# Graph network with two layer norms on one core: row statistics over two interleaved rows, and two additions moved from GpSimd to VectorE

## The chip, the cores and the metric

One NeuronCore of a Trainium2 chip runs the whole program. Five engines work side by side, each through its own instructions in order, and wait for each other only by semaphores: TensorE (PE), VectorE (DVE), ScalarE (ACT), GpSimd (POOL) and SyncE (SP, which only issues transfers). The metric is device microseconds from start to end of one execution; less is better.

## The reference

`x` has 100000 rows of 128 floats; 25000 edges have a source, a destination and one of 16 types.

```python
# layer 0: mean per (destination, type), one weight matrix per type
agg = msg_sum / jnp.maximum(cnt, 1.0)[:, None]
out = jnp.einsum('nri,rio->no', agg, W_rel) + x @ W_root + bias
x = _layernorm(x + jax.nn.relu(out))
# layer 1: messages along the edges, then an update of every node
h = jax.nn.relu(concat(x[src], x[dst], edge_attr) @ msg_W1 + msg_b1)
aggregated = segment_sum(h @ msg_W2 + msg_b2, dst)
u = jax.nn.relu(concat(x, aggregated) @ upd_W1 + upd_b1)
y = _layer_norm(x + u @ upd_W2 + upd_b2, ln_gamma, ln_beta)
x = _layernorm(x + y)
```

So each node passes three layer norms, and each end of an edge the first one once more. A layer norm needs mean and variance of each row of 128 numbers.

## The kernel before, in words

The program has four phases, each a loop of rounds that are written out twice per turn of a hardware loop.

- **Phase 1**: the edges by blocks of 256 (98 blocks): gather of end rows, multiplication by type, counts.
- **Phase 2**: 98 rounds. Each takes a group of 512 nodes (four rows per partition, a tile of 128x512) through the dense pass, and one block of edges through the weighted sum into `agg0`.
- **Phase 3**: 98 dense rounds for the other nodes, and in the same rounds the edge messages of layer 1: gather from `agg0`, first layer norm of the edge ends (`e_...`), message, sum into `agg1`.
- **Phase 4**: 49 rounds that redo the nodes with messages and scatter them to the output.

The dense pass is staggered over four rounds: in round b VectorE sums group b (`d_sum`, line 1359) and takes its row statistics (`d_bn1`, `d_aggr1`), ScalarE normalizes group b-1 (`d_norm1`, L1015), TensorE updates it, VectorE adds the residual of group b-2 (`d_add2`, L1386), and multiplies b-3 by gamma (`d_gamma`, L1402). GpSimd then adds beta to the first norm (`d_beta`, L564) and that to the gamma product (`d_residual`, L575), and VectorE takes the third norm's statistics (`d_bn3`, `d_aggr3`, L1419 and L1429). Row statistics are one instruction for each of the four rows, which leaves six numbers, and one merge of these into mean and variance.

What sets the order is the order in which each engine's round is written. On VectorE a round of phase 2 starts with `d_gamma`, and the instruction that releases ScalarE's first norm, `d_shift1` (L1350), follows soon after. In phase 3 the round starts with `equal` (L1303), which waits for TensorE's transposed keys of the round before (`sum_keys`), then `d_gamma`, and `d_shift1`. From there the ring goes on: ScalarE's norm (L1015), TensorE's transposes of its result (L650), the sum over equal keys (L724), the root product (L818), the first update product (L765), the transposes of the edge ends after `e_norm` (L1526), the message products (L849 to L851), and `sum_keys` again.

GpSimd's other work is to prepare indirect transfers (gathers L496, scatters with addition L499); in a round of phase 2 it runs two gathers, `d_residual`, `d_beta`, two scatters, in phase 3 four gathers, the two additions and two scatters.

Of the kernel before, what the change touches and what calls it, by code (L numbers as in the profile page):

```python
# [18 lines left out]
P = 128  # L19
D = 128  # L20
# [5 lines left out]
ALU = mybir.AluOpType  # L26
# [30 lines left out]
def build(nc, A, out):  # L57
# [15 lines left out]
    with ctx:  # L73
# [106 lines left out]
        d_st = sb("d_st", [P, 2, 4, 6])  # L180
        d_mv1 = [sb(f"d_mv1{i}", [P, 4, 2]) for i in range(2)]
        d_mv3 = sb("d_mv3", [P, 4, 2])
# [12 lines left out]
        e_st = sb("e_st", [P, 4, 6])  # L195
        e_mv = [sb(f"e_mv{i}", [P, 4, 2]) for i in range(2)]
# [66 lines left out]
        d_xT_ps, d_xT, d_y_ps, d_s, d_stats1, d_mv1s = (sem(f"d_{n}") for n in ("xT_ps", "xT", "y_ps", "s", "stats1", "mv1s"))  # L263
# [3 lines left out]
        d_r, d_stats3, d_mv3s, d_sd3, d_rs3, d_o = (sem(f"d_{n}") for n in ("r", "stats3", "mv3s", "sd3", "rs3", "o"))  # L267
# [4 lines left out]
        e_xT_ps, e_xT, e_y_ps, e_v, e_s, e_stats, e_mvs = (sem(f"e_{n}") for n in ("xT_ps", "xT", "y_ps", "v", "s", "stats", "mvs"))  # L272
# [205 lines left out]
        def _(pool):  # L478
# [79 lines left out]
            def d_beta(g):  # L558

                if not g.within(0, NG):  # L560
                    return
                pool.wait_ge(d_x1, g.n + 1)
                after(pool, d_r, g.n)
                pool.tensor_tensor(dx1b[:, :, :], dx1[g.slot], beta[:, :].unsqueeze(1).to_broadcast([P, 4, D]),  # L564
                                   ALU.add).then_inc(d_x1b, 1)

            def d_residual(g):

                if not g.within(0, NG):
                    return  # L570
                pool.wait_ge(d_qg, g.n + 1)
                pool.wait_ge(d_x1b, g.n + 1)

                after(pool, d_o, g.n - 1)
                pool.tensor_tensor(dr[g.slot], dq[:, :, :], dx1b[:, :, :], ALU.add).then_inc(d_r, 1)  # L575

            def phase2(b):
                gather_counts(b.back(1))
                if b.within(0, NB):
                    d_residual(b.back(3))  # L580
                    d_beta(b.back(2))
                add_sums(b.back(2), agg0, b.back(2).within(0, NB))
# [15 lines left out]
            def phase3(b):  # L598
                i = b.back(-NB)
                gather_agg0(b)  # L600
                d_residual(i.back(3))
                d_beta(i.back(2))
                add_sums(i.back(3), agg1, b.back(3).within(0, NB))
# [322 lines left out]
        def _(act):  # L926
# [125 lines left out]
            def d_root3(g, last=NG):  # L1052
                if not g.within(0, last):
                    return
                act.wait_ge(d_mv3s, g.n + 1)
                after(act, d_rs3, g.n)
                act.activation(d_small[:, SD3, :], d_mv3[:, :, 1], ACT.Sqrt, bias=eps[:, 0:1]).then_inc(d_sd3, 1)
# [32 lines left out]
            def e_root(b):  # L1090
                if not b.within(0, NB):
                    return
                act.wait_ge(e_mvs, b.n + 1)
                after(act, e_rs, b.n)
                act.activation(e_small[:, 0, :], e_mv[b.slot][:, :, 1], ACT.Sqrt, bias=eps[:, 0:1]).then_inc(e_sd, 1)
# [82 lines left out]
        def _(dve):  # L1178
# [165 lines left out]
            def d_shift1(g):  # L1344

                if not g.within(0, NG):
                    return
                dve.wait_ge(d_rs1, g.n + 1)
                after(dve, d_x1, g.n)
                stt(out=d_small[:, NM1, :], in0=d_mv1[g.slot][:, :, 0], scalar=-1.0, in1=d_small[:, RS1, :],  # L1350
                    op0=ALU.mult, op1=ALU.mult).then_inc(d_nm1, 1)
# [8 lines left out]

            def d_bn1(g):
                if not g.within(0, NG):
                    return
                dve.wait_ge(d_s, g.n + 1)
                after(dve, d_mv1s, g.n)
                for t in range(4):
                    ins = dve.bn_stats(d_st[:, 0, t, :], ds[g.slot][:, t, :])
                ins.then_inc(d_stats1, 1)

            def d_aggr1(g):  # L1370
                if not g.within(0, NG):
                    return
                dve.wait_ge(d_stats1, g.n + 1)
                after(dve, d_nm1, g.n - 1)
                apart(dve)
                for t in range(4):
                    ins = dve.bn_aggr(d_mv1[g.slot][:, t, :], d_st[:, 0, t, :])
                ins.then_inc(d_mv1s, 1)
# [26 lines left out]

            def q_residual(g):

                dve.wait_ge(d_qg, g.n + 1)
                dve.wait_ge(d_x1b, g.n + 1)
                after(dve, d_o, g.n - 1)  # L1410
                tt(dr[g.slot], dq[:, :, :], dx1b[:, :, :], ALU.add).then_inc(d_r, 1)

            def d_bn3(g, last=NG):
                if not g.within(0, last):
                    return
                dve.wait_ge(d_r, g.n + 1)
                after(dve, d_mv3s, g.n)
                for t in range(4):
                    ins = dve.bn_stats(d_st[:, 1, t, :], dr[g.slot][:, t, :])  # L1419
                ins.then_inc(d_stats3, 1)  # L1420

            def d_aggr3(g, last=NG):
                if not g.within(0, last):
                    return
                dve.wait_ge(d_stats3, g.n + 1)
                after(dve, d_nm3, g.n)
                apart(dve)
                for t in range(4):
                    ins = dve.bn_aggr(d_mv3[:, t, :], d_st[:, 1, t, :])  # L1429
                ins.then_inc(d_mv3s, 1)  # L1430
# [8 lines left out]
            def d_shift3(g, last=NG):  # L1439

                if not g.within(0, last):
                    return
                dve.wait_ge(d_rs3, g.n + 1)
                stt(out=d_small[:, NM3, :], in0=d_mv3[:, :, 0], scalar=-1.0, in1=d_small[:, RS3, :],  # L1444
                    op0=ALU.mult, op1=ALU.mult).then_inc(d_nm3, 1)

            def phase2(b):
                n = b.back(1)
                valid, dense = n.within(0, NB), b.within(0, NB)
                if dense:  # L1450
                    d_gamma(b.back(3))
                    d_inverse1(b.back(1))
                stage_sum(n, n, valid)
                if dense:
                    d_shift1(b.back(1))
                    d_add2(b.back(2))
                equal(n, valid)
                at_least_1(n)
                if dense:
                    d_bn3(b.back(3))  # L1460
                invert(n)
                if dense:
                    d_aggr3(b.back(3))
                    d_sum(b)
                stage2(b)
                if dense:
                    d_inverse3(b.back(3))
                weigh(n)
                if dense:
                    d_bn1(b)  # L1470
                    d_shift3(b.back(3))
                    d_aggr1(b)
                    d_inverse2(b.back(2))
# [42 lines left out]
            def e_norm(b):  # L1516
# [8 lines left out]
                for t in range(4):  # L1525
                    ins = ts(ex1[b.slot][:, t, :], es[b.slot][:, t, :], e_mv[b.slot][:, t, 0:1], e_small[:, 1, t:t + 1],  # L1526
                             ALU.subtract, ALU.mult)
# [16 lines left out]
            def e_bn(b):  # L1544
# [3 lines left out]
                after(dve, e_mvs, b.n)  # L1548
                for t in range(4):
                    ins = dve.bn_stats(e_st[:, t, :], es[b.slot][:, t, :])  # L1550
                ins.then_inc(e_stats, 1)

            def e_aggr(b):
                if not b.within(0, NB):
                    return
                dve.wait_ge(e_stats, b.n + 1)
                after(dve, e_x1, b.n - 1)
                apart(dve)
                for t in range(4):
                    ins = dve.bn_aggr(e_mv[b.slot][:, t, :], e_st[:, t, :])  # L1560
                ins.then_inc(e_mvs, 1)

            def phase3(b):
# [4 lines left out]
                d_inverse1(i.back(1))  # L1568
                stage_sum(m.back(-NB), m, m.within(0, NB))
# [4 lines left out]
                e_aggr(b.back(1))  # L1574
# [3 lines left out]
                d_aggr3(i.back(3))  # L1578
# [3 lines left out]
                d_aggr1(i)  # L1582
# [54 lines left out]
            def phase4(k):  # L1637
# [5 lines left out]
                if k.back(3).within(0, NQ):  # L1643
                    d_aggr3(g.back(3), last)
# [39 lines left out]
```

## Time and profile before

| | |
|---|---|
| median of three runs | 3607.02 us (3606.91 to 3609.7) |
| profiled execution, first to last instruction (span) | 3606.2 us |
| what the median has beside the span | 0.8 us |
| busy over the span | PE 79%, DVE 77%, ACT 60%, POOL 80% |
| mean granted TensorE clock | 0.931 |

The profiled execution has no time of its own in the list beside its span; the three timed runs are other executions. Shares over the whole span mix four phases with different limits, so the rows below are taken by phase. Stretches that lie within a phase: 1050 to 1850 us (phase 2), 1950 to 2950 us (phase 3), 3100 to 3550 us (phase 4).

### The profile page before, as it was taken

The numbers are of one execution on the slowest core, as the hardware profiler recorded it, in microseconds if no ns is written. First come the engines' busy times: TensorE is split into PE (matmuls) and PEld (weight loads), VectorE is DVE, ScalarE is ACT, GpSimd is POOL, SyncE is SP. The second block draws the span as 40 slices with busy tenths as digits, with TensorE's granted clock in tenths as the row PEclk, the third lists the DMA queues.
The fourth block names the chain that finished last, engine by engine and source line by source line (L and its number), as shares of the span: only waits on it lengthen the run. The fifth ranks groups of instructions, "written<-read, shape, count | busy, mean of one in ns | idle before, by whom it ended". The sixth has DMA issues, their size and how long they took to land.

```text
span 3606.2 us, 81464 instructions
## 1 busy us (share of the span) xinstructions
PE 2866.8 (79%) x18579; PEld 2260.9 (63%) x18579; DVE 2789.1 (77%) x12277; ACT 2180.6 (60%) x6813; POOL 2879.6 (80%) x2367
## 2 busy tenths in 40 slices
PE   4888888888877777778778888988898886666664
PEld 4888888888755555555556666766676665333332
DVE  4877777777778999998978888888888886556565
ACT  2333333333267777777768888887888786444443
POOL 4888888888678888888877888888888886677776
PEclk9999999999989999998989999999999998777777
DMA  6555555555523333333334444544454453122221
GB/s 186 171 160 169 162 166 164 164 167 162 146 62 73 73 73 73 73 73 73 73 70 124 122 120 127 127 122 119 127 128 118 123 127 89 55 69 69 74 70 55
DMA packets 345967, 405.55 MB, mean 112 GB/s; under 512 B 83328, under 2 KB 223258, under 8 KB 345924
## 3 DMA queue, kind: packets, MB, share of 16 engines
q1 hardware_dynamic: 217348, 304.48, 25.4%
q0 software_dynamic: 128576, 100.60, 18.0%
q8 instruction: 15, 0.25, 0.0%
q14 instruction: 28, 0.23, 0.0%
HBM read 169.10 MB, written 238.24 MB: 113 GB/s over the span
## 4 chain that ended last, share of the span: by engine, by line
POOL 30%; issue 29%; DVE 14%; PE 13%; DMA 8%; ACT 4%; POOLq 1%; DVEq 1%; ACTq 0%; SPq 0%
POOL streams L496 12%; DVE streams L1241 6%; POOL agg L499 5%; PE bank L688 5%; POOL streams L575 4%; DMA xs<-in_x,idx 4%; POOL count L499 3%; POOL out L621 2%; PE bank L650 2%; DMA agg<-put,pidx 2%; PE bank L765 2%; DVE d_st L1419 2%; PE bank L777 2%; ACT d_junk L1046 1%; POOL xs L496 1%
## 5 line engine op out<-in xcount | busy, mean ns | idle before, releaser
L688 PE MATMUL bank<-w_rel,streams 128*128 128x128 f32 x6272 | 719.5, 276 | 0.0
L499 POOL DMA_INDIRECT agg<-put,pidx x392 | 627.4, 1600 | 109.0 <-issue 90.0
L688 PEld LDWEIGHTS bank<-w_rel,streams 128*128 128x128 f32 x6272 | 711.5, 193 | 0.0
L1241 DVE SCALAR_TENSOR_TENSOR streams<-cols 128x256 f32<-128x256 f32 x1568 | 544.4, 419 | 190.8 <-PE bank L688 171.7
L650 PE MATMUL bank<-ident,streams 128*128 128x128 f32 (+1 forms) x2752 | 455.1, 293 | 210.6 <-DVE streams L1526 87.3
L650 PEld LDWEIGHTS bank<-ident,streams 128*128 128x128 f32 (+1 forms) x2752 | 309.1, 146 | 392.9 <-DVE streams L1526 165.8
L496 POOL DMA_INDIRECT streams<-agg,idx x392 | 398.0, 1015 | 121.5 <-issue 118.4
L765 PE MATMUL bank<-dx1T,u 128*128 128x512 f32 x490 | 334.5, 770 | 200.7 <-ACT dx1T L928 192.3
L966 ACT ACTIVATE same<-dq,one 128x256 bf16<-128x256 f32 x196 | 98.0, 500 | 557.3 <-DMA count<-cnt_new,put_cnt 557.3
L1070 ACT ACTIVATE streams<-streams,d_small 128x128 f32<-128x128 f32 x980 | 402.4, 482 | 38.4 <-DVE d_small L1444 32.5
L499 POOL DMA_INDIRECT count<-cnt_new,put_cnt x196 | 327.6, 1672 | 69.2 <-issue 32.0
L1419 DVE BATCH_NORM_STATS2 d_st<-streams 128x6 f32<-128x128 f32 x980 | 212.0, 277 | 202.4 <-POOL streams L575 202.3
L1015 ACT ACTIVATE streams<-streams,d_small 128x128 f32<-128x128 f32 x784 | 321.4, 481 | 39.9 <-DVE d_small L1350 39.7
L777 PE MATMUL bank<-u2c,duT 128*128 128x128 f32 x1960 | 291.2, 295 | 42.5 <-ACT duT L1038 39.3
L777 PEld LDWEIGHTS bank<-u2c,duT 128*128 128x128 f32 x1960 | 260.2, 207 | 72.9 <-ACT duT L1038 55.0
L496 POOL DMA_INDIRECT xs<-in_x,idx x196 | 225.9, 1152 | 93.3 <-issue 53.4
L1402 DVE SCALAR_TENSOR_TENSOR dq<-dt,d_small,gamma 128x128 f32<-128x128 f32 x980 | 278.7, 346 | 19.7 <-DVE d_small L1393 17.8
L1046 ACT ACTIVATE d_junk<-dt 128x128 bf16<-128x128 f32 x980 | 286.9, 296 | 2.6 <-DVE dt L1386 2.6
L564 POOL TENSOR_TENSOR dx1b<-streams,beta 128x512 f32<-128x512 f32 x196 | 248.9, 1270 | 28.9
L724 PEld LDWEIGHTS bank<-val,eq 128*128 128x128 f32 x1568 | 227.4, 216 | 63.9 <-issue 63.8
L496 POOL DMA_INDIRECT streams<-agg,qidx x196 | 205.7, 1049 | 77.0 <-issue 57.3
L575 POOL TENSOR_TENSOR streams<-dq,dx1b 128x512 f32<-128x512 f32 x196 | 250.6, 1278 | 15.3 <-DVE dq L1402 10.8
(134 smaller groups left out, 6392.5 us busy)
## 6 DMA issues: line engine op xcount, KB each, us to landing
agg<-zeros SPq DMA_DIRECT2D x394, 256.0 KB
streams<-in_x SPq DMA_DIRECT2D x196, 256.0 KB, 3.4
out<-streams SPq DMA_DIRECT2D x196, 256.0 KB
xs_kept<-xs SPq DMA_DIRECT2D x98, 128.0 KB
xd_kept<-xd SPq DMA_DIRECT2D x98, 128.0 KB, 1.7
streams<-xs_kept SPq DMA_DIRECT2D x98, 128.0 KB, 3.5
streams<-xd_kept SPq DMA_DIRECT2D x98, 128.0 KB, 3.6
y_all<-in_edge_attr SPq DMA_DIRECT2D x98, 128.0 KB, 3.3
```

The lines of the kernel that those rows point to most:

```text
L496: pool.indirect_dma_start(dst, None, table, bass.IndirectOffsetOnAxis(at, 0)).then_inc(s, 16)
L499: pool.indirect_dma_start(table, bass.IndirectOffsetOnAxis(at, 0), src, None, compute_op=ALU.add).then_inc(s, 16)
L575: pool.tensor_tensor(dr[g.slot], dq[:, :, :], dx1b[:, :, :], ALU.add).then_inc(d_r, 1)
L650: return pe.transpose(ps, rows_, ident[0:n, 0:n])
L688: mm = pe.matmul(y_ps[b.slot][:, j * D:j * D + D], masked[b.slot][:, r, j * P:j * P + P], w_rel[:, r, :], start=(r == 0), stop=(r == R - 1))
L765: mm = pe.matmul(dU_ps[:, :], u1[:, 0, :], dx1T[:, :], start=True, stop=not agg)
L777: pe.matmul(dV_ps[:, t * D:t * D + D], duT[g.slot][:, t * P:t * P + P], u2c[:, :], start=(t == 0), stop=False, skip_group_check=True)
L1015: ins = act.activation(dx1[g.slot][:, t, :], ds[g.slot][:, t, :], ACT.Identity, bias=d_small[:, NM1, t:t + 1], scale=d_small[:, RS1, t:t + 1])
L1046: ins = act.activation(d_junk[:, t, :], dt[:, t, :], ACT.Square, accum_out=d_small[:, SS2, t:t + 1])
L1070: ins = act.activation(do[g.slot][:, t, :], dr[g.slot][:, t, :], ACT.Identity, bias=d_small[:, NM3, t:t + 1], scale=d_small[:, RS3, t:t + 1])
L1241: ins = stt(out=masked[b.slot][:, r, :], in0=cols[b.slot][:, 0:2 * P], scalar=float(r), in1=cols[b.slot][:, 2 * P:4 * P], op0=ALU.is_equal ...
L1419: ins = dve.bn_stats(d_st[:, 1, t, :], dr[g.slot][:, t, :])
```

## The change

Statistics: the merge is gone. One instruction now runs over two rows, read element by element in turn (row, other row, row, ...), because the instruction keeps separate sums for even and odd positions; its six numbers are then two sets of count, mean and sum of squared deviations. The square root on ScalarE divides by 128 through its scale. A set of four rows takes two instructions over 256 elements in place of four over 128 and four merges. This holds for all statistics in phases 2 to 4.

Additions: `d_residual` and `d_beta` run on VectorE in phases 2 and 3, right behind `d_gamma` and `d_inverse1` and ahead of `stage_sum` and `d_shift1`. Phase 4 had them on VectorE before (`q_residual`, `q_beta`, L1411 and L1635).

```diff
+            def two_rows(mv, rows_):
+                for k in range(2):
+                    ins = dve.bn_stats(mv[:, 2 * k:2 * k + 2, :].rearrange("p t k -> p (t k)"),
+                                       rows_[:, 2 * k:2 * k + 2, :].rearrange("p t d -> p d t"))
+                return ins
...
             def d_bn1(g):
...
-                after(dve, d_mv1s, g.n)
-                for t in range(4):
-                    ins = dve.bn_stats(d_st[:, 0, t, :], ds[g.slot][:, t, :])
-                ins.then_inc(d_stats1, 1)
-            def d_aggr1(g):
...
-                    ins = dve.bn_aggr(d_mv1[g.slot][:, t, :], d_st[:, 0, t, :])
-                ins.then_inc(d_mv1s, 1)
+                two_rows(d_mv1[g.slot], ds[g.slot]).then_inc(d_mv1s, 1)
...
-                act.activation(d_small[:, SD1, :], d_mv1[g.slot][:, :, 1], ACT.Sqrt, bias=eps[:, 0:1]).then_inc(d_sd1, 1)
+                act.activation(d_small[:, SD1, :], d_mv1[g.slot][:, :, SQUARES], ACT.Sqrt, bias=eps[:, 0:1], scale=1.0 / D).then_inc(d_sd1, 1)
...
-                pool.tensor_tensor(dr[g.slot], dq[:, :, :], dx1b[:, :, :], ALU.add).then_inc(d_r, 1)
+                dve.tensor_tensor(dr[g.slot], dq[:, :, :], dx1b[:, :, :], ALU.add).then_inc(d_r, 1)
...
             def phase3(b):
...
                 d_gamma(i.back(3))
                 d_inverse1(i.back(1))
+                d_residual(i.back(3))
+                d_beta(i.back(2))
                 stage_sum(m.back(-NB), m, m.within(0, NB))
                 d_shift1(i.back(1))
                 stage3(b.back(-1))
                 e_bn(b.back(1))
                 d_add2(i.back(2))
-                e_aggr(b.back(1))
                 d_bn3(i.back(3))
                 d_sum(i)
                 e_scale(b.back(1))
-                d_aggr3(i.back(3))
                 e_norm(b.back(1))
                 d_bn1(i)
                 d_inverse3(i.back(3))
-                d_aggr1(i)
```

On VectorE, a round of phase 3 from `equal` to the edge statistics stood like this before (`streams` holds all double-buffered row tiles):

```order
L1303 TENSOR_SCALAR eq<-bank,pkey 128x256 x2
L1402 SCALAR_TENSOR_TENSOR dq<-dt,d_small,gamma 128x128 x4
L1342 RECIPROCAL d_small<-d_small 128x4
L1294 COPY pkey<-keys 128x2
L1295 COPY pidx<-index 128x2
L1350 SCALAR_TENSOR_TENSOR d_small<-d_mv,d_small 128x4
L1507 COPY idx<-index 128x10
L1550 BN_STATS e_st<-streams 128x6 x4
```

With the change (line numbers of the new program, some 25 lower; its `d_shift1` is L1325):

```order
L1278 TENSOR_SCALAR eq<-bank,pkey 128x256 x2
L1372 SCALAR_TENSOR_TENSOR dq<-dt,d_small,gamma 128x128 x4
L1317 RECIPROCAL d_small<-d_small 128x4
L1393 TENSOR_TENSOR streams<-dq,dx1b 128x512
L1382 TENSOR_TENSOR dx1b<-streams,beta 128x512
L1269 COPY pkey<-keys 128x2
```

The two additions now stand between gamma and `d_shift1`, on which ScalarE's norm waits.

On GpSimd, a round of phase 2 was this before:

```order
L496 DMA cnt<-count,idx 128x1 x2
L575 TENSOR_TENSOR streams<-dq,dx1b 128x512
L564 TENSOR_TENSOR dx1b<-streams,beta 128x512
L499 DMA agg<-put,pidx 100864x128 x2
```

and is this with the change:

```order
L495 DMA cnt<-count,idx 128x1 x2
L498 DMA agg<-put,pidx 100864x128 x2
```

Only the indirect transfers stay there.

## Rows read from the trace of the kernel before

**Rows 1.** Busy time of each engine within phases 2, 3 and 4.

```profile
core 0: us, PE busy (x) PEld busy (x) DVE busy (x) ACT busy (x) POOL busy (x), PEclk, DMA share, GB/s
...
1050.00:1850.00 800.00, 620.20 (x3361) 438.14 (x3360) 728.25 (x3100) 624.54 (x2032) 689.24 (x533) 0.91 0.35 73
1950.00:2950.00 1000.00, 896.09 (x5842) 693.12 (x5840) 817.40 (x4028) 807.15 (x2485) 841.16 (x687) 1.00 0.49 124
3100.00:3550.00 450.00, 286.22 (x980) 159.60 (x978) 271.76 (x1188) 213.42 (x718) 346.69 (x340) 0.75 0.24 69
```

**Rows 2.** VectorE by line, 1050 to 1850 us: busy us, mean ns | idle before.

```profile
L1295 DVE COPY pidx<-index 128x2 int32 x89 | 84.3, 947 | 0.0
...
L1350 DVE SCALAR_TENSOR_TENSOR d_small<-d_mv,d_small 128x4 f32<-128x4 f32 x89 | 41.0, 461 | 0.0
```

**Rows 3.** Timeline of a round of phase 2: start us, duration us, instruction.

```profile
1400.01 1.14 DVE L1402 SCALAR_TENSOR_TENSOR dq<-dt,d_small,gamma 128x128 f32<-128x128 f32 x4 [0.40 <-DVE d_small L1393]
...
1401.60 1.90 DVE L1350 SCALAR_TENSOR_TENSOR d_small<-d_mv,d_small 128x4 f32<-128x4 f32 x1
...
1402.19 1.28 POOL L575 TENSOR_TENSOR streams<-dq,dx1b 128x512 f32<-128x512 f32 x1
...
1404.87 0.86 DVE L1419 BATCH_NORM_STATS2 d_st<-streams 128x6 f32<-128x128 f32 x4
...
1405.91 0.38 DVE L1429 BATCH_NORM_AGGREGATE d_mv<-d_st 128x2 f32<-128x6 f32 x4
1406.21 0.68 DVE L1359 SCALAR_TENSOR_TENSOR streams<-bank,streams 128x512 f32<-128x512 f32 x1
...
1408.71 0.18 DVE L1393 RECIPROCAL d_small<-d_small 128x4 f32<-128x4 f32 x1
...
1408.92 1.14 DVE L1402 SCALAR_TENSOR_TENSOR dq<-dt,d_small,gamma 128x128 f32<-128x128 f32 x4
```

**Rows 4.** VectorE by line, 1950 to 2950 us.

```profile
L1419 DVE BATCH_NORM_STATS2 d_st<-streams 128x6 f32<-128x128 f32 x344 | 75.0, 281 | 168.1 <-POOL streams L575 168.1
...
L1295 DVE COPY pidx<-index 128x2 int32 x86 | 21.9, 254 | 0.0
```

**Rows 5.** VectorE by line and shape, whole span: two instructions over 392 elements.

```profile
L1197 DVE COPY keys<-bank 128x392 f32<-128x392 f32 x2 | 1.6, 856 | 1.7 <-PE bank L650 1.7
...
L1212 DVE TENSOR_TENSOR to_dump<-dump,keys 128x392 f32<-128x392 f32 x1 | 0.6, 568 | 0.0
```

**Rows 6.** Timeline of phase 4, where VectorE already does both additions.

```profile
3300.11 1.14 DVE L1402 SCALAR_TENSOR_TENSOR dq<-dt,d_small,gamma 128x128 f32<-128x128 f32 x4
...
3301.28 0.69 DVE L1411 TENSOR_TENSOR streams<-dq,dx1b 128x512 f32<-128x512 f32 x1
...
3302.08 0.69 DVE L1635 TENSOR_TENSOR dx1b<-streams,beta 128x512 f32<-128x512 f32 x1
```

**Rows 7.** Timeline of a round of phase 3, the ring from `equal` to `equal`.

```profile
2406.61 0.87 DVE L1303 TENSOR_SCALAR eq<-bank,pkey 128x256 f32<-128x256 f32 x2
...
2408.65 0.20 DVE L1350 SCALAR_TENSOR_TENSOR d_small<-d_mv,d_small 128x4 f32<-128x4 f32 x1
...
2409.05 1.64 ACT L1015 ACTIVATE streams<-streams,d_small 128x128 f32<-128x128 f32 x4
...
2410.91 0.66 PE L650 MATMUL bank<-ident,streams 128*128 128x128 f32 x4
...
2415.54 0.66 PE L650 MATMUL bank<-ident,streams 128*128 128x128 f32 x4 [0.82 <-DVE streams L1526]
...
2417.33 0.38 PE L650 MATMUL bank<-ident,pkey 128*128 128x128 f32 x2
...
2418.18 0.87 DVE L1303 TENSOR_SCALAR eq<-bank,pkey 128x256 f32<-128x256 f32 x2
```

**Rows 8.** What GpSimd waited for, 1950 to 2950 us: total, times, longest.

```profile
POOL streams L496 <- issue: 105.0, 344, 0.3
```

**Rows 9.** GpSimd by line, 3100 to 3550 us.

```profile
L496 POOL DMA_INDIRECT streams<-agg,qidx x171 | 180.6, 1056 | 52.1 <-issue 50.6 <-ACT streams L1070 1.5
```

More of the change, by code:

```diff
@@ L179, in build @@
         duT = [sb(f"duT{i}", [P, 4 * P]) for i in range(2)]
-        d_st = sb("d_st", [P, 2, 4, 6])
-        d_mv1 = [sb(f"d_mv1{i}", [P, 4, 2]) for i in range(2)]
-        d_mv3 = sb("d_mv3", [P, 4, 2])
+        MEAN, SQUARES = 1, 2
+        d_mv1 = [sb(f"d_mv1{i}", [P, 4, 3]) for i in range(2)]
+        d_mv3 = sb("d_mv3", [P, 4, 3])
         d_small = sb("d_small", [P, 9, 4])
@@ L194, in build @@
         hT = [flat(y_all[:, 18 + 2 * i:20 + 2 * i, :]) for i in range(2)]
-        e_st = sb("e_st", [P, 4, 6])
-        e_mv = [sb(f"e_mv{i}", [P, 4, 2]) for i in range(2)]
+        e_mv = [sb(f"e_mv{i}", [P, 4, 3]) for i in range(2)]
         e_small = sb("e_small", [P, 2, 4])
@@ L266, in build @@
         d_x1b, d_qg, d_nm3 = sem("d_x1b"), sem("d_qg"), sem("d_nm3")
-        d_r, d_stats3, d_mv3s, d_sd3, d_rs3, d_o = (sem(f"d_{n}") for n in ("r", "stats3", "mv3s", "sd3", "rs3", "o"))
+        d_r, d_mv3s, d_sd3, d_rs3, d_o = (sem(f"d_{n}") for n in ("r", "mv3s", "sd3", "rs3", "o"))
         d_stored = sems("d_stored")
@@ L1056, in d_root3 @@
                 after(act, d_rs3, g.n)
-                act.activation(d_small[:, SD3, :], d_mv3[:, :, 1], ACT.Sqrt, bias=eps[:, 0:1]).then_inc(d_sd3, 1)
+                act.activation(d_small[:, SD3, :], d_mv3[:, :, SQUARES], ACT.Sqrt, bias=eps[:, 0:1], scale=1.0 / D).then_inc(d_sd3, 1)
             def d_norm3(g, last=NG):
@@ L1094, in e_root @@
                 after(act, e_rs, b.n)
-                act.activation(e_small[:, 0, :], e_mv[b.slot][:, :, 1], ACT.Sqrt, bias=eps[:, 0:1]).then_inc(e_sd, 1)
+                act.activation(e_small[:, 0, :], e_mv[b.slot][:, :, SQUARES], ACT.Sqrt, bias=eps[:, 0:1], scale=1.0 / D).then_inc(e_sd, 1)
             def e_copy_xT(b):
@@ L1349, in d_shift1 @@
                 after(dve, d_x1, g.n)
-                stt(out=d_small[:, NM1, :], in0=d_mv1[g.slot][:, :, 0], scalar=-1.0, in1=d_small[:, RS1, :],
+                stt(out=d_small[:, NM1, :], in0=d_mv1[g.slot][:, :, MEAN], scalar=-1.0, in1=d_small[:, RS1, :],
                     op0=ALU.mult, op1=ALU.mult).then_inc(d_nm1, 1)
@@ L1404, in d_gamma, with d_beta, d_residual @@
                 ins.then_inc(d_qg, 1)
+            def d_beta(g):
+                if not g.within(0, NG):
+                    return
+                dve.wait_ge(d_x1, g.n + 1)
+                after(dve, d_r, g.n)
+                dve.tensor_tensor(dx1b[:, :, :], dx1[g.slot], beta[:, :].unsqueeze(1).to_broadcast([P, 4, D]),
+                                   ALU.add).then_inc(d_x1b, 1)
+            def d_residual(g):
+                if not g.within(0, NG):
+                    return
+                dve.wait_ge(d_qg, g.n + 1)
+                dve.wait_ge(d_x1b, g.n + 1)
+                after(dve, d_o, g.n - 1)
+                dve.tensor_tensor(dr[g.slot], dq[:, :, :], dx1b[:, :, :], ALU.add).then_inc(d_r, 1)
             def q_residual(g):
@@ L1416, in d_bn3 @@
                 dve.wait_ge(d_r, g.n + 1)
[L1417 to L1425, printed above, removed]
                 after(dve, d_nm3, g.n)
[L1427 to L1430, printed above, removed]
+                two_rows(d_mv3, dr[g.slot]).then_inc(d_mv3s, 1)
             def d_inverse3(g, last=NG):
@@ L1443, in d_shift3 @@
                 dve.wait_ge(d_rs3, g.n + 1)
-                stt(out=d_small[:, NM3, :], in0=d_mv3[:, :, 0], scalar=-1.0, in1=d_small[:, RS3, :],
+                stt(out=d_small[:, NM3, :], in0=d_mv3[:, :, MEAN], scalar=-1.0, in1=d_small[:, RS3, :],
                     op0=ALU.mult, op1=ALU.mult).then_inc(d_nm3, 1)
@@ L1547, in e_bn @@
                 dve.wait_ge(e_s, b.n + 1)
[L1548 to L1556, printed above, removed]
                 after(dve, e_x1, b.n - 1)
[L1558 to L1561, printed above, removed]
+                two_rows(e_mv[b.slot], es[b.slot]).then_inc(e_mvs, 1)
             def phase3(b):
```

35 lines of the change are left out of this document (5 added, 30 removed).

## The prediction

> **What bounds the kernel now.** I first cut the span by phases [rows 1], because the page's shares mix them. A round's length is a stretch divided by the count of an instruction that runs once in it: in phase 2, 800 us over 89 copies of L1295 [rows 1, 2] are 8.99 us; in phase 3, 1000 us over 86 [rows 1, 4] are 11.63 us; in phase 4, 450 us over 171 gathers in fours [rows 1, 9] are 10.5 us.
>
> Phase 2: VectorE is busy for 728 of 800 us [rows 1], the fullest engine; GpSimd follows with 689, but VectorE does not wait for it by semaphore there. It is held by it in another way. In the round of rows 3 the tiny L1350 (4 elements) takes 1.90 us from 1401.60 to 1403.50, and GpSimd's addition L575 ends at 1403.47. The same shows in the means: the two-element copy L1295 takes 947 ns and L1350 461 ns [rows 2], since in each round one of the small instructions there meets L575. In phase 3, where they meet only gathers being prepared, L1295 takes 254 ns [rows 4]. So I read the long ones as GpSimd's addition keeping VectorE from starting, some 1.7 us a round.
>
> Phase 3: GpSimd is busy for 841 of 1000 us [rows 1] and another 105 us stand ahead of its gathers with nothing awaited but issue [rows 8]; with the like gaps ahead of its scatters it never rests. VectorE waits for its addition L575 for 168.1 us, 1.95 us a round [rows 4]. TensorE is busy for 896 of 1000, at a granted clock of 1.00 [rows 1].
>
> Phase 4: a gather takes 1056 ns and 0.3 us of issue [rows 9], the scatters about the same; eight of them fill the 10.5 us. VectorE has 272 of 450 us to do [rows 1].
>
> **The additions.** Phase 4 already does this pair on VectorE: from the end of gamma (3300.11 + 1.14 = 3301.25) to the end of L1635 (3302.77) are 1.52 us [rows 6], with the wait of the second on the first in it. GpSimd loses two additions a round, of 1.28 us in rows 3.
>
> In phase 2 the stretch from gamma's start to the end of L1350 is 3.49 us now [rows 3]. After: gamma 1.14, the pair 1.52, then two copies and L1350 at some 0.1 us each, 2.95 in all. That saves 0.54 us: the pair costs 1.2 us more than the pauses that it fills, and the hold of 1.75 goes.
>
> **The statistics.** Four instructions over 128 elements take 0.86 us [rows 3], the last of them 0.28 [rows 4], so they follow each other by 0.19 us. An element costs about 1 ns (692 ns for 512 in rows 6 against 568 for 392 in rows 5), so one over 256 contiguous elements would take 0.33 us to the next one's start. But the two rows lie 512 bytes apart and are read in turn, and no row of this trace shows such a read. The nearest is L1197, which writes every element 32 bytes behind the last: 856 ns for 392 elements, against 568 for L1212, which writes them side by side [rows 5]. That is 0.73 ns more an element (part of it may be that L1197 reads PSUM), or 0.19 us for 256. Ends: nothing, 0.33 us; twice the time per element, 0.59 us. I take the row: 0.52 us.
>
> A set occupies VectorE for 1.34 us now, from L1419's start to L1359's [rows 3]; two instructions take 0.65, 1.04 or 1.19 us. The first set of a phase 2 round saves 0.69, 0.30 or 0.15 us; in the second, where another small instruction already fills the pause ahead of the merge, I take 0.1 less.
>
> On this the Trainium skill speaks (Advanced Engine Details and Errata, section Memory Cachelines): SBUF is read in 16-byte lines, and without a second access to the same line its latency isn't hidden, so that a read that changes line at every element is slower. The page gives no size; if that were one more cycle an element, the sum would be that of the second case below, and by the row alone it is the first. Nothing in this trace reads that way, so the page can't be held against a row here.
>
> **The sum.** Phase 2: 0.54 + 0.30 + 0.20 = 1.04 us a round on VectorE. Not all of it arrives: with a round of 7.95 us, ScalarE (624.5/89 = 7.0 us) and TensorE (7.0 us, at a clock of 0.91) [rows 1] are nearly full too, and L1393, which ends VectorE's round, needs ScalarE's square root of the same round. I take 0.2 off: 0.82 us, and over 98 rounds 80 us.
>
> Phase 3: by busy time the gain looks large. VectorE's round without its wait is 11.63 - 1.95 = 9.68 us; it gains the pair less the overlap of a reciprocal (1.45) and loses 3 x 0.25: 10.4. GpSimd falls by 2.55 to about 9.1. TensorE has 10.4. But the pair was put ahead of L1350, and L1350 is a link of a ring [rows 7]. `equal` starts at 2406.61; L1350 ends 2.24 us later; ScalarE's norm runs 1.64; TensorE's transposes start at 2410.91 and, through four products, the transposes of 2415.54 and three message products, `sum_keys` ends at 2417.71; only then can the next `equal` run. Now this ring has slack: 0.47 us before `equal`, 0.82 us where TensorE waits for `e_norm` (L1526), and 0.27 us between norm and transposes (0.22 us from 2410.69 to 2410.91 and the rest ahead of the norm, less a handover). With 11.57 us from `equal` to `equal`, the ring itself needs 10.0. The pair adds 1.45: 11.45. So GpSimd's wait goes, and the ring takes its place: 11.63 to 11.45, 0.17 us with rounding, 17 us over 98 rounds.
>
> Phase 4 stays with GpSimd's preparation; the saved merges only lengthen VectorE's waits. Phase 1 is untouched. The transition into phase 3 and ScalarE's extra scale I cost at nothing.
>
> Together 97 us from 3606.2 + 0.8, which is the median as well: **3510 us**.
>
> **The rivals.**
>
> 1. *The interleaved read takes twice the time an element.* Phase 2 saves 0.54 + 0.15 + 0.05 = 0.74 us, less 0.12 for the other engines, 0.62; phase 3 has VectorE at 10.9 us beside a ring of 11.45, I take 0.13: 61 + 13 = 74 us, 3533 us. The difference of the two rows leaves this open.
> 2. *It costs nothing extra.* VectorE would save 1.8 us in phase 2, but ScalarE and TensorE stop it at about 7.8 us: 1.2 us, with 0.2 in phase 3 137 us, 3470 us. L1197 speaks against it.
> 3. *The ring of phase 3 does not close* (the norm is not held by L1350 as I read it). Then TensorE's 10.4 us and some 0.3 of waits bound it: 0.93 us a round, with phase 2 some 171 us, 3436 us. Against it: the norm starts 0.2 us after L1350's end [rows 7].
> 4. *Slower by the read.* At three times the time an element each instruction is 0.27 us dearer than in rival 1: four of them make phase 2 0.45 us slower than now, and six put VectorE's phase 3 round at 12.5 us, 0.9 more than now: 44 + 85 us, 3736 us. It turns at about 0.77 us for one statistics instruction of 256 elements (0.69 to the next start). Nothing in the trace is that slow an element.
> 5. *Slower by the hold.* If preparing transfers holds VectorE as the addition does, the 1.75 us stay and phase 2 pays 1.21 - 0.5 = 0.71 us a round: 70 - 17 = 53 us, 3660 us. Against it: the hold ended with L575 in rows 3, and the 254 ns of rows 4.
>
> **How the numbers follow.** The forecast has 0.35, rival 1 0.27, rival 2 0.18, rival 3 0.05, rival 4 0.06, rival 5 0.04, and a read between rivals 1 and 4 with no change 0.05. Within 0.2% (7 us) a measurement could not tell a change. Faster is the sum of the first four, 0.85; same 0.05; slower 0.10. The range runs from 3455, below rival 2, to 3590, which takes in rival 1 with waits that I did not see; it leaves out rivals 3 to 5 and the unchanged case, 0.20.
>
> **What would show it.** Right: no L1350 or L1295 above 0.3 us in phase 2; statistics near 0.57 us of duration and 0.52 us apart; phase 2 rounds near 8.2 us; in phase 3 no wait of VectorE for GpSimd, but one of `equal` for TensorE, TensorE no longer waiting for `e_norm` but for ScalarE's norm, rounds near 11.45. Phase 4 unchanged at 10.5. Wrong: statistics above 0.69 us apart, long small instructions that end with a gather, or phase 3 rounds under 11.

## The result, and the profile after

The changed kernel takes 3573.85 us (median of four runs, 3567.18 to 3578.08) beside 3608.36 us for the kernel before on the same chip: a ratio of 0.9904 [0.9888, 0.992]. That is 34.5 us faster, where 97 were forecast. The time lies within the range that was given, but not for the reasons given, as the phases show.

I cut both spans at the starts of `d_sum` (L1359 before, L1334 after), which runs once a round:

```
stretch                          before             after              difference
phase 2, 96 rounds          867.5 us (9.04 each)  763.9 us (7.96 each)   -103.6
into phase 3                 56.1                  53.7                    -2.4
phase 3, 94 rounds         1097.4   (11.67)      1176.2   (12.51)         +78.8
rest (phase 4 and the end)  586.0                 583.5                    -2.5
```

With 0.1 us at the start the differences are 29.8 us of gain, and so are the two spans (3606.2 and 3576.3, to 0.1). Phase 2 won more than the 80 us forecast; phase 3, which was to win 17 us, lost 79.

The windows of the changed kernel, by phase (columns as in [rows 1], slightly other stretches):

```profile
core 0: us, PE busy (x) PEld busy (x) DVE busy (x) ACT busy (x) POOL busy (x), PEclk, DMA share, GB/s
1050.00:1700.00 650.00, 525.09 (x3106) 366.21 (x3106) 568.38 (x2045) 580.75 (x1876) 427.73 (x327) 1.00 0.38 83
1950.00:2900.00 950.00, 812.39 (x5133) 646.63 (x5132) 760.02 (x2343) 706.95 (x2196) 564.44 (x453) 0.96 0.46 115
3100.00:3500.00 400.00, 256.67 (x874) 143.88 (x874) 223.35 (x836) 189.88 (x637) 307.65 (x304) 0.73 0.23 70
```

In phase 3 no engine is full any more: VectorE 80%, TensorE 86% (90% before, [rows 1]), GpSimd 59% (84% before). Everything waits for something else, which is how a ring looks. In phase 2 VectorE (87%) and ScalarE (89%) are about equal.

VectorE by line in phase 2, 1050 to 1800 us (as [rows 2]):

```profile
L1339 DVE BATCH_NORM_STATS2 d_mv<-streams 128x6 f32<-128x256 f32 x368 | 138.8, 418 | 0.0
...
L1363 DVE RECIPROCAL d_small<-d_small 128x4 f32<-128x4 f32 x92 | 16.4, 178 | 66.2 <-ACT d_small L1025 66.2
...
L1270 DVE COPY pidx<-index 128x2 int32 (+1 forms) x91 | 14.6, 161 | 0.0
L1325 DVE SCALAR_TENSOR_TENSOR d_small<-d_mv,d_small 128x4 f32<-128x4 f32 x92 | 14.3, 155 | 0.0
```

The copy of two elements takes 161 ns and L1325 155, where they took 947 and 461 [rows 2]: the hold, which was no semaphore wait, is gone with GpSimd's additions. A statistics instruction takes 418 ns. The reciprocal waits for ScalarE's square root, 66.2/92 = 0.72 us a round. Before, the same wait (of L1393 for L1050) was 4.3 us in all from 1050 to 1850 us; it is the stop that the prediction put into phase 2's sum. The granted clock of this phase is 1.00, where it was 0.91 [rows 1].

The same in one round of phase 2, the timeline of VectorE (as [rows 3]):

```profile
1401.16 0.69 DVE L1393 TENSOR_TENSOR streams<-dq,dx1b 128x512 f32<-128x512 f32 x1
1401.95 0.69 DVE L1382 TENSOR_TENSOR dx1b<-streams,beta 128x512 f32<-128x512 f32 x1
...
1402.70 0.15 DVE L1325 SCALAR_TENSOR_TENSOR d_small<-d_mv,d_small 128x4 f32<-128x4 f32 x1
...
1404.23 0.75 DVE L1339 BATCH_NORM_STATS2 d_mv<-streams 128x6 f32<-128x256 f32 x2
...
1404.96 0.67 DVE L1334 SCALAR_TENSOR_TENSOR streams<-bank,streams 128x512 f32<-128x512 f32 x1
...
1407.64 0.18 DVE L1363 RECIPROCAL d_small<-d_small 128x4 f32<-128x4 f32 x1 [0.81 <-ACT d_small L1025]
```

A set of statistics now lasts from 1404.23 to the start of `d_sum` (L1334) at 1404.96, 0.73 us, where it lasted 1.34 to the same place [rows 3]. Two instructions end 0.75 us after the first one's start at 418 ns each, so the second starts 0.33 us behind the first.

Phase 3, what was waited for between 1950 and 2900 us (total, times, longest):

```profile
POOL agg L498 <- ACT put L903: 270.8, 76, 4.9
...
ACT streams L990 <- DVE d_small L1325: 143.8, 76, 2.8
PE bank L625 <- ACT streams L990: 137.6, 76, 2.7
...
DVE eq L1278 <- PE bank L625: 61.2, 75, 2.2
...
DVE pkey L1269 <- DMA agg<-put,pidx: 44.1, 37, 1.5
```

VectorE's wait for GpSimd's addition (168.1 us in [rows 4]) is gone. In its place the waits go round: ScalarE's norm waits for VectorE's L1325, TensorE's transposes (L625) for the norm, `equal` (L1278) for TensorE. The last row is the one that the prediction didn't have: in 37 of 75 rounds the key copy L1269, the first instruction of `stage_sum`, waits for a DMA, the scatters of the round before. L1325 stands behind it.

One such round on the timeline, between one `equal` and the next:

```profile
2400.79 1.06 PE L793 MATMUL bank<-w_root,y_all 128*128 128x128 f32 x8
...
2404.32 1.90 POOL L498 DMA_INDIRECT agg<-put,pidx  x1 [0.30 <-DVE streams L1513]
...
2405.21 0.88 DVE L1278 TENSOR_SCALAR eq<-bank,pkey 128x256 f32<-128x256 f32 x2 [0.46 <-PE bank L625]
...
2409.90 0.17 DVE L1269 COPY pkey<-keys 128x2 f32 x1 [1.25 <-DMA agg<-put,pidx]
...
2410.34 1.65 ACT L990 ACTIVATE streams<-streams,d_small 128x128 f32<-128x128 f32 x4 [2.53 <-DVE d_small L1325]
...
2412.04 0.66 PE L625 MATMUL bank<-ident,streams 128*128 128x128 f32 x4 [2.41 <-ACT streams L990]
...
2413.59 1.92 PE L793 MATMUL bank<-w_root,y_all 128*128 128x128 f32 x8
2413.92 0.38 ACT L903 ACTIVATE put<-bank 128x256 f32<-128x256 f32 x1 [0.51 <-PE bank L699]
...
2419.51 0.88 DVE L1278 TENSOR_SCALAR eq<-bank,pkey 128x256 f32<-128x256 f32 x2 [1.97 <-PE bank L625]
```

And the chain of waits over the same stretch (start us, us, what):

```profile
2393.72 0.09 DVE eq L1278
...
2404.32 5.44 DMA agg<-put,pidx
2409.90 0.09 DVE pkey L1269
2410.15 0.17 DVE d_small L1325
```

From 2393.72 to 2405.21 a round takes 11.49 us; the next, to 2419.51, takes 14.30, one of the longest. The chain passes through the DMA: the second scatter is issued at 2404.32 and landed 5.44 us later; the key copy waits 1.25 us for it, L1325 starts 4.94 us behind `equal` (2.04 before, [rows 7]), TensorE waits 2.41 us for the norm, and its eight products of L793 then take 1.92 us where they took 1.06 a round earlier, behind a wait of 1.29 us. While the slow ones run the granted clock is 0.50, the lower of TensorE's two levels (1.2 instead of 2.4 GHz; same columns as above):

```profile
2413.60:2415.50 1.90, 1.90 (x10) 1.68 (x9) 1.60 (x7) 1.58 (x10) 0.27 (x1) 0.50 0.00 0
```

All rounds fall into these two kinds. Measured from `equal` to `equal` on the timeline between 1950 and 2900 us, the 38 rounds in which the copy doesn't wait take 11.55 us on average, and the 36 in which it waits 13.67 (12.31 to 14.56).

Phase 4 is as before: GpSimd is busy for 307.65 of 400 us, 77%, as with 346.69 of 450 [rows 1].

### The profile page after: what moved, and what is told of

It is laid out like the page before. It is cut to its first block, busy times and chain, and to the rows that moved or that the text cites. A ratio compares the mean times of both kernels' runs of the same rounds, so it can differ in the third digit from the quotient of the medians.

```text
span 3576.3 us, 77598 instructions
## 1 busy us (share of the span) xinstructions
PE 2841.9 (79%) x18579; PEld 2262.1 (63%) x18579; DVE 2693.3 (75%) x9435; ACT 2181.1 (61%) x6813; POOL 2400.9 (67%) x1975
## 4 chain that ended last, share of the span: by engine, by line
PE 21%; issue 17%; ACT 17%; DMA 16%; DVE 14%; POOL 11%; DVEq 1%; SPq 1%; ACTq 1%; POOLq 0%
DMA agg<-put,pidx 10%; ACT streams L990 7%; ACT d_junk L1021 6%; DVE streams L1216 6%; PE bank L625 6%; POOL count L498 5%; PE bank L663 4%; DMA xs<-in_x,idx 4%; PE bank L699 3%; POOL out L596 3%; POOL streams L495 2%; PE bank L752 2%; DVE dq L1372 2%; PE bank L740 2%; DVE streams L1393 1%
## 5 line engine op out<-in xcount | busy, mean ns | idle before, releaser
L498 POOL DMA_INDIRECT agg<-put,pidx x392 | 655.5, 1672 | 591.9 <-ACT put L903 512.5
L625 PE MATMUL bank<-ident,streams 128*128 128x128 f32 (+1 forms) x2752 | 452.3, 293 | 294.5 <-ACT streams L990 195.8
L625 PEld LDWEIGHTS bank<-ident,streams 128*128 128x128 f32 (+1 forms) x2752 | 318.7, 146 | 455.7 <-ACT streams L990 256.0
L495 POOL DMA_INDIRECT streams<-agg,idx x392 | 390.4, 996 | 129.3 <-issue 118.6
L740 PE MATMUL bank<-dx1T,u 128*128 128x512 f32 x490 | 319.7, 738 | 170.0 <-ACT dx1T L903 170.0
L1339 DVE BATCH_NORM_STATS2 d_mv<-streams 128x6 f32<-128x256 f32 x882 | 332.4, 418 | 0.1
L752 PE MATMUL bank<-u2c,duT 128*128 128x128 f32 x1960 | 282.7, 289 | 30.6 <-ACT duT L1013 25.9
L752 PEld LDWEIGHTS bank<-u2c,duT 128*128 128x128 f32 x1960 | 246.6, 198 | 66.8 <-ACT duT L1013 49.0
L495 POOL DMA_INDIRECT cnt<-count,idx x196 | 199.0, 1016 | 80.2 <-issue 62.1
L699 PEld LDWEIGHTS bank<-val,eq 128*128 128x128 f32 x1568 | 212.4, 203 | 52.4 <-issue 51.0
L596 POOL DMA_INDIRECT out<-streams,oidx x196 | 195.4, 997 | 68.4 <-issue 52.4
```

The lines of the kernel that those rows point to most:

```text
L495: pool.indirect_dma_start(dst, None, table, bass.IndirectOffsetOnAxis(at, 0)).then_inc(s, 16)
L498: pool.indirect_dma_start(table, bass.IndirectOffsetOnAxis(at, 0), src, None, compute_op=ALU.add).then_inc(s, 16)
L625: return pe.transpose(ps, rows_, ident[0:n, 0:n])
L740: mm = pe.matmul(dU_ps[:, :], u1[:, 0, :], dx1T[:, :], start=True, stop=not agg)
L752: pe.matmul(dV_ps[:, t * D:t * D + D], duT[g.slot][:, t * P:t * P + P], u2c[:, :], start=(t == 0), stop=False, skip_group_check=True)
L1339: ins = dve.bn_stats(mv[:, 2 * k:2 * k + 2, :].rearrange("p t k -> p (t k)"), rows_[:, 2 * k:2 * k + 2, :].rearrange("p t d -> p d t"))
```

## The experiments

**Theory.** Phase 3 became slower because L1325, a link of the ring, stands behind two things: the two additions, and a key copy that waits for the scatter's landing. This wait closes a second branch of the ring: norm, transposes, the sum over equal keys (L699), which stands behind them in TensorE's order, `put`, scatters, landing, next key copy, next L1325, next norm. **Rivals:** VectorE's load by itself (the pair costs 1.4 us of VectorE wherever it stands); TensorE's lower clock alone; the interleaved read of the statistics.

The runs below change the changed kernel except where said otherwise. The order behind `d_inverse1` in phase 3 is `d_residual`, `d_beta`, `stage_sum`, `d_shift1` there.

**L1325 ahead of both** (e1)

```diff
                 d_inverse1(i.back(1))
+                d_shift1(i.back(1))
                 d_residual(i.back(3))
                 d_beta(i.back(2))
                 stage_sum(m.back(-NB), m, m.within(0, NB))
-                d_shift1(i.back(1))
```

> The changed kernel with one instruction moved in phase 3 alone: d_shift1, which releases ScalarE's first norm, stands ahead of the two additions and of the key copies instead of behind them. Theory (ring and landing): the additions hold the norm, the norm holds TensorE and the sum over keys, that holds the scatter, and the scatter's landing holds the next round's key copies and with them the norm again; TensorE's long wait then costs it clock. With the norm released early, phase 3 rounds fall from 12.6 to 10.7 to 11.0 us, no wait of the key copy for a scatter, clock 1.00, whole time 3395 to 3430 us. Rival (load): phase 3 is slower because VectorE has more to do or because GpSimd no longer paces it; order doesn't matter and the time stays within 10 us of 3574.

Measured: 3359.78 us, ratio 0.9304 [0.9272, 0.9337]; phase 3 has 10.18 us a round, phase 2 stays at 7.96. It is faster than the 3395 to 3430 us expected. Its window in phase 3:

```profile
1950.00:2700.00 750.00, 750.00 (x5005) 596.90 (x5005) 722.44 (x2285) 691.29 (x2138) 547.80 (x443) 1.00 0.57 142
```

TensorE is busy without a gap. One round on the timeline:

```profile
2405.05 0.87 DVE L1278 TENSOR_SCALAR eq<-bank,pkey 128x256 f32<-128x256 f32 x2
2407.12 0.16 DVE L1325 SCALAR_TENSOR_TENSOR d_small<-d_mv,d_small 128x4 f32<-128x4 f32 x1
2407.44 1.64 ACT L990 ACTIVATE streams<-streams,d_small 128x128 f32<-128x128 f32 x4
2408.65 0.16 DVE L1269 COPY pkey<-keys 128x2 f32 x1
```

L1325 starts 2.07 us behind `equal`, as before [rows 7]; the key copy follows 1.5 us later and waits for nothing. VectorE does exactly the same work as in the changed kernel, so the rival of its load is refuted: with the same instructions a round takes 2.33 us less. The place of one instruction of 160 ns is worth 214 us.

**Only the keys behind L1325** (e2), the pair still ahead

```diff
                 d_beta(i.back(2))
+                d_shift1(i.back(1))
                 stage_sum(m.back(-NB), m, m.within(0, NB))
-                d_shift1(i.back(1))
```

> The changed kernel with the two key copies of phase 3 put behind d_shift1; the additions stay ahead of it. Theory (ring and landing): the wait for the scatter no longer stands ahead of the norm, the additions still do: every round is like the short ones now, 11.4 us, clock 1.00, time about 3465 us. If the additions alone made the loss, rounds stay near 12.6 and the time at 3574; rival (load) expects 3574 as well.

Measured: 3465.3 us, 0.9611 [0.9577, 0.9644]; 11.32 us a round, granted clock 1.00. The mean is the predicted one, and from `equal` to `equal` every round between 1950 and 2750 us lies near it, at 11.15 to 11.78 us. (From `d_sum` to `d_sum` the same rounds alternate between about 9.95 and 12.6 us, because `d_sum` stands behind the copy, which still waits in half of them.) The wait, 1950 to 2700 us:

```profile
DVE pkey L1269 <- DMA agg<-put,pidx: 37.2, 33, 1.4
```

It now stands behind L1325, so that the norm isn't held by it.

**Only the pair behind L1325** (e8), the keys still ahead

```diff
-                d_residual(i.back(3))
-                d_beta(i.back(2))
                 stage_sum(m.back(-NB), m, m.within(0, NB))
                 d_shift1(i.back(1))
+                d_residual(i.back(3))
+                d_beta(i.back(2))
```

> The changed kernel with the two additions of phase 3 put behind the key copies and d_shift1, so that the key copies, with their wait for the scatter, are what stands ahead of the norm: the fourth of four orders (changed kernel: additions and keys ahead, 12.51 us a round in phase 3; keys behind: 11.32; both behind: 10.18). If the landing makes a ring of its own, whoever delays it: sum over keys and copy some 6 us into the round, two scatters of 1.6 us with issue, 3.5 to 5.4 us from the second's start to landing, then the key copy 1.9 us into the next round: 10.9 to 11.5 us a round, 3430 to 3490 us. If the landing is only late because the additions delayed the norm ahead of it: 10.2 us a round and 3360 us, as with both behind.

Measured: 3401.45 us, 0.9425 [0.9388, 0.9461]; 10.68 us a round, under the 10.9 to 11.5 expected. The copy waits in nearly every round, for 0.6 us at most:

```profile
DVE pkey L1269 <- DMA agg<-put,pidx: 31.6, 70, 0.6
```

So the landing wait holds the norm without the pair too. But it comes about in another way than in the changed kernel. Here the copy comes early, since the pair no longer stands ahead of it. A round of e8, second scatter and copy, and then the same two of the kernel before:

```profile
2401.05 1.58 POOL L498 DMA_INDIRECT agg<-put,pidx  x1 [0.30 <-issue]
2404.64 0.17 DVE L1269 COPY pkey<-keys 128x2 f32 x1 [0.56 <-DMA agg<-put,pidx]
```

```profile
2404.38 1.56 POOL L499 DMA_INDIRECT agg<-put,pidx  x1 [0.30 <-issue]
2408.53 0.31 DVE L1294 COPY pkey<-keys 128x2 f32 x1
```

In e8 the copy starts 3.36 to 3.65 us behind the scatter, in all 75 rounds between 1950 and 2750 us, and has waited for its landing. Before, it started 3.95 to 4.17 us behind it (81 rounds to 2900 us) and waited for nothing, so the landing took no longer than that. In the changed kernel's long round above the copy would have come 4.33 us behind the scatter (2409.90 - 1.25 - 2404.32) and met no wait, had the landing been as short; but it took 5.44 us, and in the 35 waiting rounds to 2850 us the copy starts 5.16 to 5.82 us behind the scatter. So in the changed kernel it is the landing itself that is late. This goes with the pair ahead of L1325: second scatters are prepared in 1.56 to 1.60 us in every such round of before, e1 and e8, and in 1.88 to 1.91 in the waiting rounds of the changed kernel and of e2 (1.83 to 1.93 in the other rounds of the changed kernel, so the preparation alone doesn't tell the two apart). Why was not tried. In the last part of the landing shown, 2407.00 to 2409.80 us, the DMA share is 1.06, with loads and stores of SyncE under way; that these hold it up is not shown.

The three runs and the changed kernel make a table of phase 3 rounds by what stands ahead of L1325:

```
                     keys behind      keys ahead
pair behind          10.18 (e1)       10.68 (e8)
pair ahead           11.32 (e2)       12.51 (changed kernel)
```

The pair ahead costs 1.14 us, the keys ahead 0.50, both 2.33: 0.69 more than the sum of the two. Neither ring alone is as long as the round of the changed kernel.

**TensorE kept working while it waits for the norm** (e5)

```diff
-            def d_transpose_x1(g):
+            def d_transpose_x1(g, filler=0):
...
+                if filler:
+                    pe.wait_ge(d_xT, g.n + 2 if g.back(-1).within(0, NG) else g.n + 1)
+                    for t in range(filler):
+                        transpose(dT_ps[:, (t % 4) * P:(t % 4) * P + P], ident[:, :])
...
-                d_transpose_x1(i.back(1))
+                d_transpose_x1(i.back(1), 8)
```

> The changed kernel with eight transposes of the identity (some 1.3 us) added on TensorE in phase 3, into the PSUM bank that the first norm's transposes fill next, ahead of the wait for that norm. They change no result and fill a wait. Theory (the wait for the scatter costs twice, once itself and once by the clock that TensorE loses in its long wait): the clock stays at 1.00, the 1.6 us of slowed products in a long round go, long rounds near 12.7 instead of 14.3 from equal to equal, about 0.7 us a round on average, 3500 to 3520 us. Rival (the clock is a by-product and the round is set by the landing alone): 3570 us or, with the added work, more.

Measured: 3548.48 us, 0.9847 [0.9815, 0.9878]; 12.18 us a round. A round in which the copy waits (2417.40 to 2429.94 us from `equal` to `equal`), with the fillers, from the timeline; then the phase's window and the copy's wait:

```profile
2421.77 1.09 PE L625 MATMUL bank<-ident 128*128 128x128 f32 x8
...
2424.04 0.66 PE L625 MATMUL bank<-ident,streams 128*128 128x128 f32 x4 [1.18 <-ACT streams L994]
...
2425.43 1.06 PE L797 MATMUL bank<-w_root,y_all 128*128 128x128 f32 x8
```

```profile
1950.00:2900.00 950.00, 883.98 (x5930) 707.24 (x5930) 787.79 (x2420) 728.16 (x2264) 580.39 (x469) 1.00 0.49 119
```

```profile
DVE pkey L1273 <- DMA agg<-put,pidx: 47.4, 43, 1.4
```

With more work on TensorE the kernel is 25 us faster than the changed one: the clock is 1.00 instead of 0.96 and the products after the wait take 1.06 us again. The rounds in which the copy waits take 12.69 us on average, near the 12.7 expected, where they took 13.67: 41 of 43 lie at 12.9 or below, in the changed kernel 12 of 36. The sum expected 0.7 us a round because it started from 14.3, one of the longest. What comes off is 0.33 us of the mean round. The ring and its landing wait remain, so the clock adds to the loss and isn't its cause. Taken off, 0.69 - 0.33 = 0.36 us of the table's surplus is left, which I put down to the longer landing; no run separates it.

**Statistics only** (e3) and **additions only** (e4, the kernel before with the two additions on VectorE at the same places)

```diff
             def phase2(b):
...
+                    d_residual(b.back(3))
+                    d_beta(b.back(2))
...
             def phase3(b):
...
+                d_residual(i.back(3))
+                d_beta(i.back(2))
```

These four lines stand in GpSimd's functions in e3, where they were before; in e4 they stand in VectorE's, where the change puts them, and the statistics are those of before.

> The statistics over two rows, with both additions back on GpSimd where they were before. Theory: phase 2 keeps the hold of 1.7 us on VectorE's small instructions and has GpSimd nearly full (8.8 us of work a round), phase 3 stays at GpSimd's 11.6 us: 3585 to 3605 us. Rival (the statistics bring the gain of phase 2 by themselves): phase 2 at 8.2 us a round, 3525 us.

> The kernel before with both additions on VectorE, in the places of the changed kernel, and the old statistics with their merge. Theory (ring and landing): phase 2 gains the 0.54 us of its front part, 8.4 to 8.5 us a round; phase 3 pays ring and landing as the changed kernel does, 12.6 to 12.9 us; together 3645 to 3665 us, slower than before. Rival (the loss of phase 3 belongs to the new statistics): phase 3 at 11.5, 3550 us.

Measured: e3 3590.68 us, 0.9937 [0.9916, 0.9959]; e4 3627.02 us, 1.0056 [1.0029, 1.0083], slower than before. By phases:

```
                  phase 2 round   phase 3 round
before                9.04            11.67
statistics (e3)       9.04            11.56
additions (e4)        8.53            12.39
both                  7.96            12.51
```

With the statistics alone, VectorE keeps the hold in phase 2, and in phase 3 the wait for GpSimd's addition (lines of phase 2, then waits of 1950 to 2900 us):

```profile
L1294 DVE COPY pidx<-index 128x2 int32 x72 | 71.4, 991 | 0.0
```

```profile
DVE d_mv L1363 <- POOL streams L574: 221.8, 83, 2.9
```

With the additions alone, the hold is gone and phase 3 has the landing wait already:

```profile
L1271 DVE COPY pidx<-index 128x2 int32 x77 | 12.4, 161 | 0.0
```

```profile
DVE pkey L1270 <- DMA agg<-put,pidx: 45.9, 39, 1.4
```

So the loss of phase 3 belongs to the additions; e4 took a little less than the 3645 to 3665 us expected. In phase 2 the statistics are worth nothing by themselves, but 0.57 us once the additions have left GpSimd. What GpSimd waited for in phase 2 says why, first before (1050 to 1850 us), then in e3 (1050 to 1700 us):

```profile
POOL cnt L496 <- issue: 47.5, 155, 0.5
POOL agg L499 <- issue: 37.4, 164, 0.3
```

```profile
POOL cnt L495 <- issue: 41.4, 136, 0.3
POOL agg L498 <- issue: 30.0, 130, 0.3
```

GpSimd is busy for 689 of 800 us before [rows 1] and for 556 of 650 in e3. The rest are short gaps ahead of each instruction, most of them with nothing awaited but issue; only 10.0 us before and 9.2 us in e3 are put down to another engine. So GpSimd never rests in phase 2 either, with six instructions and their gaps filling the round, and as long as it keeps the additions the round can't fall below about 9 us, whatever VectorE saves. With the additions gone GpSimd does wait, in the changed kernel 142.6 us for `put` from 1050 to 1700 us. In the same step the granted clock of phase 2 goes from 0.91 to 1.00; how much of e4's 0.51 us is the clock, how much GpSimd and how much the hold was not separated.

**The same statistics over rows side by side** (e7), so that nothing is read in turn

```diff
-                                       rows_[:, 2 * k:2 * k + 2, :].rearrange("p t d -> p d t"))
+                                       rows_[:, 2 * k:2 * k + 2, :].rearrange("p t d -> p (t d)"))
```

> The changed kernel with each statistics instruction reading its two rows one behind the other instead of element by element in turn; what it leaves is then the statistics of two mixed halves, so the output is not the reference's. If the interleaved read costs nothing, an instruction takes the same 418 ns and the time stays at 3574 within 10 us; if it costs what I put into the sum (0.19 us each), it takes 230 ns.

Measured: 3580.52 us, 0.9922 [0.9895, 0.9949], as fast as the changed kernel within the intervals. VectorE by line from 1050 to 1750 us in e7, where the changed kernel has 418 ns for the same 352 instructions:

```profile
L1339 DVE BATCH_NORM_STATS2 d_mv<-streams 128x6 f32<-128x256 f32 x352 | 131.7, 417 | 0.0
```

The order of the read costs nothing.

**L1325 first in phase 2 as well** (e6, e1 with one more line)

```diff
                     d_inverse1(b.back(1))
+                    d_shift1(b.back(1))
                     d_residual(b.back(3))
                     d_beta(b.back(2))
                 stage_sum(n, n, valid)
                 if dense:
-                    d_shift1(b.back(1))
                     d_add2(b.back(2))
```

> The kernel of e1 with d_shift1 ahead of the additions in phase 2 as well. Theory: phase 2 is held by the loop from gamma through the third norm's statistics and ScalarE's two square roots back to VectorE's L1363, in which d_shift1 has no part: rounds stay at 7.9 to 8.0 us and the time within 10 us of e1 (3360). Rival (the first norm's ring bounds phase 2 as it does phase 3): rounds fall to 7.5, 3315 us.

Measured: 3357.73 us, 0.9309 [0.9275, 0.9343], with 7.93 us a round in phase 2 and 10.18 in phase 3: no difference from e1. In phase 2 an earlier release of the norm changes nothing. These two are the best versions run: 214 to 216 us faster than the change as made.

## Why the prediction was wrong

**The step that failed** is phase 3's: "GpSimd's wait goes, and the ring takes its place: 11.63 to 11.45". Its first half holds: GpSimd's wait is gone. The ring that I followed holds as well; rounds without a landing wait are as long as it said (11.55 us on average). What failed is that I took this ring for the only one. I put the pair ahead of L1350 and saw the 1.45 us that it adds there, but never asked what else stands between: `stage_sum`, whose first copy may not run until the scatters of the round before have landed. I put this wait at nothing without looking at it. In phase 3 of the trace of before it is not among VectorE's waits, but in phase 2 it is, for the same copy (1050 to 1850 us, the view of [rows 2]):

```profile
L1294 DVE COPY pkey<-keys 128x2 f32 x88 | 46.6, 530 | 17.0 <-DMA agg<-put,pidx 15.8
```

With the pair ahead the landing takes 5.2 to 5.8 us up to the copy in about half of the rounds of phase 3, where it took at most 4.17 before; in these rounds the copy waits, and with it L1325 and the norm. Moving both things behind L1325 removes the whole loss (e1), and moving only the copies takes the wait out of the norm's way (e2). The round is 12.51 us, 1.06 more than forecast, some 100 us over the phase. Of it e5 puts 0.33 us on the lower clock after TensorE's waits, which I hadn't priced either.

**Misread in phase 2:** what bounds it. The prediction has VectorE as the fullest engine and GpSimd behind it with 689 of 800 us, without the gaps ahead of its transfers, which it did count in phase 3. With them GpSimd was full in phase 2 as well, and VectorE's savings alone could not have shortened the round: e3 has the saving of the statistics and stays at 9.04 us. The change took GpSimd's load off in the same step; only so could what VectorE saves arrive.

**Mis-sized, in the other direction:** the statistics. I took 0.52 us from one start to the next, from L1197's surplus in [rows 5]; it is 0.33 us, what rival 2 said. L1197 writes with a stride and reads PSUM; neither tells of a strided read in SBUF, and e7 shows that this read costs nothing. The Trainium skill's rule on reads that change line at every element (Advanced Engine Details and Errata, section Memory Cachelines) shows no effect here: 418 against 417 ns. Phase 2 therefore won 1.08 us a round instead of 0.82. Rival 2 named 1.2 and its cause of the stop, ScalarE, is what the wait of 66.2 us shows.

**Right:** the hold by GpSimd's additions and its end (161 and 155 ns; e3 keeps it, e4 loses it); the pair at 0.69 us each; the front part's saving of 0.54 us in size (e4 gives 9.04 - 8.53 = 0.51, with GpSimd's relief and a higher clock in it); phase 4 unchanged; scaling and transition at nothing to speak of. Rivals 4 and 5 are refuted, by 418 ns and by the missing hold. Rival 3, that L1350 doesn't hold the norm, is refuted by e1: it holds it so firmly that moving it gives 2.33 us a round. That phase 3 could go to 10.18 us, where TensorE is full, was within reach of the reading "TensorE has 10.4" (a little high), but not with the order as written.

**What came out right by chance:** the time lies in the range because phase 2's surplus (24 us) met a part of phase 3's loss.

**Left open:** why the landing takes longer with the pair ahead; the 0.36 us of interaction in phase 3; what the clock gave in phase 2.

## What to carry to other kernels

Where work is put ahead of an instruction on which a ring turns, list everything that already stands between the two, and ask of each wait there that shows nothing today by how much it is not late; here it was the landing of a transfer, which the same copy already waited for in another phase. Count an engine's gaps of issue as its work before calling another one the fullest. Put the small instruction that another engine waits for ahead of everything that only must be done some time: here the place of one of 160 ns decided between 3574 and 3360 us. And price an access pattern by a row of the same kind of access, or keep both ends; a strided write out of PSUM said nothing of a strided read.

## What the runs showed of the hardware

- A statistics instruction over 256 elements takes 418 ns read in turn from two rows 512 bytes apart and 417 ns side by side; over 128 it took 281 ns [rows 4].
- Small VectorE copies that took 947 ns beside GpSimd's additions take 161 ns without them, while GpSimd still prepares its transfers.
- A scatter with addition landed 5.44 us after its preparation on GpSimd began, which took 1.90 us; in e8 the same second scatter was prepared in 1.58 us, and the copy that awaited it started 3.59 us after that began. What makes the difference was not tried.
- After a wait of 2.41 us TensorE ran at the lower of its two clock levels for a while (granted clock 0.50 from 2413.60 to 2415.50 us, eight products in 1.92 us instead of 1.06). After the wait of 1.29 us a round earlier, and with eight filler transposes ahead of a wait of 1.18 us (e5), the same products took 1.06 us.
